# Position bias and causal mask of attention: two one-row matmuls per score chunk, or one VectorE addition of a loaded table

### What is the reference?

```python
xn = layernorm(x)
q = (xn @ Wq).reshape(b, s, 32, 128);  k, v = split(xn @ Wkv)     # one K/V head of 128
scores = einsum('bqhd,bkd->bhqk', q, k) * 128**-0.5
bias = slopes[h] * (k_pos - q_pos)          # slopes[h] = 2**(-(h+1)/4)
attn = softmax(where(k_pos <= q_pos, scores + bias, -inf))
out = x + einsum('bhqk,bkd->bqhd', attn, v).reshape(b, s, 4096) @ Wo + ffn(xn)
# ffn: 64 experts of rank 8, gate by top 16 of 64; (z * gate) @ B.T * 2
```

### Which lines change?

The two bias matmuls per score chunk and the addition of the triangular mask to the last 128 columns go. A table `ab` of bias and mask (128 x 2176 float32 for each head) is loaded instead of the row of 2 x 2176, and VectorE adds its slice to every score chunk, out of PSUM into a float32 row buffer in SBUF (`vsp`). One exponential over the whole row (up to 2048 columns) takes the place of one for each chunk, and gives the whole sum, so the `reduce_sum` goes. Heads with narrow windows (the first nine) use buffers of 1024 columns and hold back the transposes and value products by two pairs, not one. The buffer of the probabilities is released after the value products. Every transpose raises the semaphore, not only the last of a group. The table is loaded from SyncE's queue, the row before from GpSimd's. The buffers of the output stage move behind the row buffers.

```diff
     v_xstage2 = [scratch[:, 0:4096]]
     v_xnstage = astream[:, 4096:8192]
-    v_brow = scratch[0:1, 4096:6272].bitcast(BF16)
+    v_sp = [scratch[:, 0:2048], scratch[:, 2048:4096]]
+    v_ab = scratch[:, 4096:6272]
     v_un = [astream[:, s * 2048:(s + 1) * 2048] for s in range(4)]
     v_ut = [scratch[:, 6272:6528].bitcast(BF16), scratch[:, 6528:6784].bitcast(BF16)]
-    v_xrd = [scratch[:, 0:512], scratch[:, 512:1024]]
-    v_ost = [scratch[:, 1024:1536], scratch[:, 1536:2048]]
+    v_xrd = [scratch[:, 4096:4608], scratch[:, 4608:5120]]
+    v_ost = [scratch[:, 5120:5632], scratch[:, 5632:6144]]
...
-        p.need("gpsimd", ("abbuf",))
-        ab_ds = p.op("gpsimd", lambda E: E.dma_start(
-            out=v_brow, in_=dbh[0:1].rearrange("h a b -> h (a b)")),
-            inc="dsab", incby=16)
+        for sem in ("dsr0", "dsr1", "do0", "do1"):
+            p.wait("sync", sem, p.cur(sem))
+        p.need("sync", ("abbuf",))
+        ab_ds = p.op("sync", lambda E: E.dma_start(out=v_ab, in_=dab[0]),
+                     inc="dsab", incby=16)
         scnt = 0
         for h in range(H):
             qdrain_through(h // 2)
-            p.wait("tensor", "dsab", ab_ds)
-            p.wait("tensor", "dv", dv_ones)
-            hb = h % 2
-            p.wait("vector", "dv", dv_eps)
-            p.need("vector", ("bq", hb))
-            dv_bq = p.op("vector", lambda E, sl=SLOPES[h], b=hb: E.tensor_scalar(
-                c_bq[b], ioc[:], -sl, -40.0, ALU.mult, ALU.add), inc="dv")
-            p.wait("vector", "dgp", ld_ioc)
-            p.wait("scalar", "dv", dv_bq)
+            p.wait("vector", "dsab", ab_ds)
             W = WIN[h]
+            narrow = (W + 255) <= 1024
+            if h > 0 and (narrow != ((WIN[h - 1] + 255) <= 1024)):
+                while tv_pend:
+                    emit_tv(tv_pend.pop(0))
+            wh = 1024 if narrow else 2048
+            nun = 8192 // wh
+            nsp = 4096 // wh
+            lag = 2 if narrow else 1
             qt_info = []
             for qt in range(NT):
                 q0 = tok0 + qt * 128
                 kb_lo = max(0, ((q0 - W) // 128) * 128) if q0 - W > 0 else 0
                 qt_info.append((q0, kb_lo, q0 + 128 - kb_lo))
-            last_bias_pe = None
+            last_tt_dv = None
             if h == 0:
                 un_ready = {}
+                un_view = {}
                 tv_pend = []
+
...
-                                         ss=qt % 4, oo=off: E.transpose(
+                                         uv=un_view[(hh_, qt)], oo=off: E.transpose(
                                 ps_t[b][:, col:col + 128],
-                                v_un[ss][:, oo:oo + 128], ident[:]),
-                                inc="pe" if on == len(ops) - 1 else None)
+                                uv[:, oo:oo + 128], ident[:]), inc="pe")
                             last_tp_qt[qt] = pe_tp
...
-                p.release(("un", (2 * g_) % 4), "pe",
-                          last_tp_qt.get(2 * g_, pe_av_last))
-                p.release(("un", (2 * g_ + 1) % 4), "pe",
-                          last_tp_qt.get(2 * g_ + 1, pe_av_last))
+                for qtr in (2 * g_, 2 * g_ + 1):
+                    uv = un_view[(hh_, qtr)]
+                    b0 = uv.offset // 1024
+                    nb = uv.shape[-1] // 1024
+                    for blk in range(b0, b0 + nb):
+                        p.release(("unb", blk), "pe", pe_av_last)
...
                     nch = (L + 511) // 512
-                    us = qt % 4
+                    spar = qt % nsp
+                    us = qt % nun
+                    vsp = scratch[:, spar * wh:spar * wh + wh]
+                    vun = astream[:, us * wh:us * wh + wh]
+                    un_view[(h, qt)] = vun
+                    for blk in range(spar * wh // 1024, (spar + 1) * wh // 1024):
+                        p.need("vector", ("spb", blk))
                     p.wait("tensor", "dv", qevac[(h, qt // 4)])
-                    exp_last_ac = None
                     for ci in range(nch):
                         colw = min(512, L - ci * 512)
                         bank = scnt % 2
                         scnt += 1
                         p.need("tensor", ("ps_s", bank))
-                        broff = kb_lo - q0 + S + ci * 512
-                        p.op("tensor", lambda E, b=bank, hh=h, qq=qt, k0=kb_lo,
-                             cc=ci, w=colw: E.matmul(
+                        pe_sc = p.op("tensor", lambda E, b=bank, hh=h, qq=qt, k0=kb_lo,
+                                     cc=ci, w=colw: E.matmul(
                             ps_s[b][:, 0:w], QC[:, hh, qq * 128:(qq + 1) * 128],
                             kT[:, k0 + cc * 512: k0 + cc * 512 + w],
-                            start=True, stop=False), inc="pe")
-                        p.op("tensor", lambda E, b=bank, bo=broff, w=colw: E.matmul(
-                            ps_s[b][:, 0:w], onesr[:], v_brow[:, bo:bo + w],
-                            start=False, stop=False))
-                        pe_sc = p.op("tensor", lambda E, b=bank, bo=broff + 2176, w=colw:
-                                     E.matmul(
-                            ps_s[b][:, 0:w], onesr[:], v_brow[:, bo:bo + w],
-                            start=False, stop=True), inc="pe")
-                        last_bias_pe = pe_sc
-                        gate_sem, gate_val = "pe", pe_sc
-                        if ci == nch - 1:
-                            dcol = (L - 128) - ci * 512
-                            p.wait("vector", "pe", pe_sc)
-                            gate_val = p.op("vector", lambda E, b=bank, dc=dcol:
-                                            E.tensor_tensor(
-                                ps_s[b][:, dc:dc + 128], ps_s[b][:, dc:dc + 128],
-                                tri[:], ALU.add), inc="dv")
-                            gate_sem = "dv"
-                        p.wait("scalar", gate_sem, gate_val)
-                        p.need("scalar", ("un", us))
-                        exp_last_ac = p.op("scalar", lambda E, b=bank, ss=us, cc=ci,
-                                           w=colw, bb=hb: E.activation(
-                            v_un[ss][:, cc * 512:cc * 512 + w], ps_s[b][:, 0:w], AF.Exp,
-                            bias=c_bq[bb], accum_out=c_zc(ss, cc)), inc="ac")
-                        p.release(("ps_s", bank), "ac", exp_last_ac)
-                    p.release(("bq", hb), "ac", exp_last_ac)
-                    p.wait("vector", "ac", exp_last_ac)
-                    dv_z = p.op("vector", lambda E, ss=us, n=nch: E.reduce_sum(
-                        c_Z[ss], cols[:, 24 + ss * 4:24 + ss * 4 + n], axis=AX.X),
-                        inc="dv")
-                    p.wait("vector", "dv", dv_z)
+                            start=True, stop=True), inc="pe")
+                        p.wait("vector", "pe", pe_sc)
+                        aboff = kb_lo - q0 + S + ci * 512
+                        dv_tt = p.op("vector", lambda E, b=bank, cc=ci, w=colw, vv=vsp,
+                                     ao=aboff: E.tensor_tensor(
+                                         vv[:, cc * 512:cc * 512 + w],
+                                         ps_s[b][:, 0:w], v_ab[:, ao:ao + w], ALU.add),
+                                     inc="dv")
+                        p.release(("ps_s", bank), "dv", dv_tt)
+                        last_tt_dv = dv_tt
+                    p.wait("scalar", "dv", last_tt_dv)
+                    for blk in range(us * wh // 1024, (us + 1) * wh // 1024):
+                        p.need("scalar", ("unb", blk))
+                    ac_exp = p.op("scalar", lambda E, uv=vun, vv=vsp, ss=us, LL=L:
+                                  E.activation(
+                        uv[:, 0:LL], vv[:, 0:LL], AF.Exp,
+                        bias=c_negB, accum_out=c_Z[ss]), inc="ac")
+                    for blk in range(spar * wh // 1024, (spar + 1) * wh // 1024):
+                        p.release(("spb", blk), "ac", ac_exp)
+                    p.wait("vector", "ac", ac_exp)
                     dv_rz = p.op("vector", lambda E, ss=us: E.reciprocal(c_rz[ss], c_Z[ss]),
                                  inc="dv")
                     p.wait("vector", "dv", dv_rz)
-                    un_ready[(h, qt)] = p.op("vector", lambda E, ss=us, LL=L:
+                    un_ready[(h, qt)] = p.op("vector", lambda E, uv=vun, ss=us, LL=L:
                                              E.tensor_scalar_mul(
-                        v_un[ss][:, 0:LL], v_un[ss][:, 0:LL], c_rz[ss]), inc="dv")
+                        uv[:, 0:LL], uv[:, 0:LL], c_rz[ss]), inc="dv")
                 tv_pend.append((h, g, qt_info))
-                if len(tv_pend) > 1:
+                if len(tv_pend) > lag:
                     emit_tv(tv_pend.pop(0))
             if h == H - 1:
                 while tv_pend:
                     emit_tv(tv_pend.pop(0))
```

(96 more changed lines are left out.)

### Where does the old version spend its time?

How to read it: one execution, slowest core, us unless ns; L and a number is a source line. 1 busy time by engine, 2 the same in 40 slices (tenths; PEclk the granted TensorE clock), 3 DMA queues, 4 the chain that set the end, 5 groups by cost and what they waited for, 6 DMA issues and landing times.

```text
span 5693.0 us, 55930 instructions; the slowest of 8 cores (5602.7 to 5693.0 us)
## 1 busy us (share of the span) xinstructions
PE 4391.4 (77%) x19392; PEld 1848.5 (32%) x19392; DVE 1142.3 (20%) x3506; ACT 1275.1 (22%) x3136; POOL 201.0 (4%) x238
## 2 busy tenths in 40 slices
PE   1676677777766599964776778888888888889999
PEld 1332222322222244432322333333333333334444
DVE  4211212211223200023112222221222222220000
ACT  4001112112233200012011223333334444440000
POOL 0000000000000000000000000000000000000000
PEclk9887777777755599986877777777675556568889
DMA  5342222112100267733422221121110000043554
GB/s 127 47 53 27 30 30 30 19 27 30 15 1 1 34 129 151 151 93 96 59 30 30 30 30 16 15 30 16 15 16 1 1 1 1 1 67 89 122 126 100
DMA packets 286062, 268.64 MB, mean 47 GB/s; under 512 B 28736, under 2 KB 250960, under 8 KB 283744
## 3 DMA queue, kind: packets, MB, share of 16 engines
q0 software_dynamic: 246624, 164.39, 20.8%
q1 hardware_dynamic: 20736, 67.12, 3.9%
q10 hardware_dynamic: 18432, 33.56, 1.5%
HBM read 395.79 MB, written 33.55 MB: 75 GB/s over the span
## 4 chain that ended last, share of the span: by engine, by line
PE 65%; DVE 9%; DMA 9%; ACT 9%; issue 7%; DVEq 1%; ACTq 0%; POOL 0%; SPq 0%; POOLq 0%
PE ps_a L436 18%; PE ps_a L697 16%; PE ps_c L567 7%; PE ps_s L604 6%; ACT astream L624 6%; PE ps_s L600 5%; DMA wstream<-wq 4%; PE ps_s L608 4%; PE ps_t L531 3%; DMA scratch<-x 2%; DVE scratch L541 2%; PE ps_a L702 2%; DVE ps_s L617 2%; DVE cols L206 1%; ACT scratch L544 1%
## 5 line engine op out<-in xcount | busy, mean ns | idle before, releaser
L436 PE MATMUL ps_a<-xnT,wstream 128*128 128x512 bf16 x4096 | 1075.2, 429 | 109.0 <-DMA wstream<-wq 108.9
L624 ACT ACTIVATE astream<-ps_s,cols 128x512 bf16<-128x512 f32 (+3 forms) x1088 | 666.8, 613 | 2037.9 <-DVE ps_s L617 1048.6
L567 PE MATMUL ps_c<-scratch,vT 128*128 128x256 bf16 x1959 | 554.8, 387 | 731.4 <-DVE scratch L541 324.8
L697 PE MATMUL ps_a<-xnT,QC 128*128 128x512 bf16 x4096 | 957.4, 395 | 34.9 <-DMA wstream<-bwt 34.0
L436 PEld LDWEIGHTS ps_a<-xnT,wstream 128*128 128x128 bf16 x4096 | 445.1, 109 | 711.2 <-issue 346.6
L697 PEld LDWEIGHTS ps_a<-xnT,QC 128*128 128x128 bf16 x4096 | 412.8, 101 | 558.0 <-issue 201.2
L600 PE MATMUL ps_s<-kT,QC 128*128 128x512 bf16 (+3 forms) x1088 | 488.5, 449 | 71.3 <-ACT astream L624 69.2
L608 PE MATMUL ps_s<-scratch,onesr 1*128 1x512 bf16 (+3 forms) x1088 | 502.6, 462 | 0.0
L531 PE MATMUL ps_t<-identsb,astream 128*128 128x128 bf16 x3593 | 497.3, 294 | 0.0
L604 PE MATMUL ps_s<-scratch,onesr 1*128 1x512 bf16 (+3 forms) x1088 | 489.3, 450 | 0.0
L567 PEld LDWEIGHTS ps_c<-scratch,vT 128*128 128x128 bf16 x1959 | 168.5, 115 | 912.8 <-issue 899.5
(11 more groups left out here) (73 smaller groups left out, 1602.8 us busy)
## 6 DMA issues: line engine op xcount, KB each, us to landing
wstream<-wq POOLq DMA_DIRECT2D x64, 1024.0 KB, 13.6
xnT<-wo POOLq DMA_DIRECT2D x64, 1024.0 KB, 22.4
scratch<-x SPq DMA_DIRECT2D x16, 2048.0 KB, 7.9
scratch<-x SPq DMA_DIRECT2D x128, 256.0 KB, 4.3
out<-scratch ACTq DMA_DIRECT2D x128, 256.0 KB, 4.4
astream<-awt POOLq DMA_DIRECT2D x16, 1024.0 KB, 10.9
wstream<-bwt POOLq DMA_DIRECT2D x16, 512.0 KB, 32.9
wstream<-wkv POOLq DMA_DIRECT2D x4, 1024.0 KB, 12.7
```

The source lines that it names most:

```text
L436: E.matmul(ps_a[b][:], wq_half_view[hh][:, kk % 16, mm * 128:(mm + 1) * 128], xnT[:, kk, t2 * 512:(t2 + 1) * 512], start=(kk == 0), stop=( ...
L567: E.matmul(ps_c[b][:, 0:256], vT[:, jj * 128:(jj + 1) * 128], u[:, c0:c0 + 256], start=st, stop=fin), inc="pe")
L624: w=colw, bb=hb: E.activation(v_un[ss][:, cc * 512:cc * 512 + w], ps_s[b][:, 0:w], AF.Exp, bias=c_bq[bb], accum_out=c_zc(ss, cc)), inc="ac")
L697: p.op("tensor", lambda E, b=bank, kk=k, pp=par, tt=t: E.matmul(ps_a[b][:], QC[:, kk, tt * 128:(tt + 1) * 128], wo_view[pp][:, kk, :], sta ...
```

### What were the times without the change?

| what | value |
|---|---|
| time, two runs | 5632.03 and 5868.93 us (median 5750.48) |
| profiled execution: time / span of its slowest core | 5694.56 / 5693.0 us |
| spans of the 8 cores | 5602.7 to 5693.0 us |
| mean granted TensorE clock of that core | 0.744 of full speed |
| TensorE matmul busy | 4391.4 us (77%) |
| VectorE busy | 1142.3 us (20%) |
| ScalarE busy | 1275.1 us (22%) |
| chain that ended last, by engine | PE 65%, DVE 9%, DMA 9%, ACT 9%, issue 7% |
| query projections L436, 4096 matmuls | 1075.2 us busy, 429 ns each |
| value products L567 | 554.8 us busy, 731.4 us idle before |
| read from HBM | 395.79 MB, 75 GB/s over the span |

### What did the forecast say?

TensorE paced late tiles before; VectorE's serial chain would take over at about the same pace. Savings and losses over 256 pairs summed to 30 to 60 us off some 5690 us: forecast 5640 us, range 5480 to 5830 us.

### Did it help?

Run time went down by 2.4%.

The changed kernel took 5514.78 us (median; 5510.91 us at best), the kernel before 5756.12 us (5632.03 us at best). Without the runs in which one die ran at a lower clock, the ratio is 0.9757, with a 95% interval of 0.9714 to 0.9799: 2.4% faster. Fastest against fastest it is 121 us, 2.2%.

What follows compares the result with a forecast made beforehand.

Steps and rivals of the forecast that it cites:

- within 2%: Whole kernel: time within 2% of before, chance 0.46, beside 0.28 for faster and 0.26 for slower by over 2%.
- should hide behind the previous head's value products: Attention, each head's bias load: its 1.1 MB should be hidden by the previous head's value products.
- The trade of matmuls for additions: Attention score chunks: 992 us of bias matmuls leave TensorE, some 650 us of additions go to VectorE; the 992 don't come back.
- pace of such a tile: Attention, late tile of 1920 keys: 5.9 us through VectorE's chain after, beside 5.71 us at TensorE's pace before.
- The longer wait at the end of a pair: Attention, end of each tile pair: a wait already there before gets somewhat longer; no separate size given.
- Per pair of tiles: Attention: 0.5 to 1.5 us saved with long rows at low clock; nothing or 0.5 us lost with 600 to 1000 keys at high clock.
- The sum of 30 to 60 us: Attention, over all 256 tile pairs: 30 to 60 us saved in all, of some 5690 us.
- The rival on the slower side: VectorE's serial chain costs 0.7 us more per high-clock tile, more query projections at 1.2 GHz: about 5850 us; chance 0.26 (slower by over 2%).

### Why was the prediction right in direction and short in size?

The forecast was 5640 us, 30 to 60 us below before, in a range of 5480 to 5830 us, with "within 2%" as the likeliest outcome. The kernel took 5514.8 us, 2.4% faster. That is inside the range, but the gain was about 120 us (118 us by the medians of cores 4 to 7), twice to four times the forecast, and most of it came from a part that the forecast had counted as nothing. So it was the width of the range that held the result, not the sum. The 5640 us were also counted from the 5690 us of the profiled run, in which two cores ran the last stage 55 us longer at a lower clock (570.8 beside 515.3 us); the fastest run of before, 5632.03 us, lay below the forecast already.

**The main cause.** The larger part of the gain is the queue from which the bias is loaded. In the kernel before, each head's bias row is issued by GpSimd and has to wait until the last bias matmul of the head has freed the single buffer; the weights that GpSimd issues behind it wait with it. With that load alone moved to SyncE's queue, and the bias still made by matmuls, the span fell from 5619.2 to 5550.0 us (medians of cores 4 to 7), and to 5544.2 us in a second run, about 70 of the 118 us. In the other direction, with the changed kernel's table load put back on GpSimd's queue and the first x tile of chunk 1 loaded late again, as before, it rose from 5501.0 to 5597.5 us, of which the x tile accounts for some 10. With the row moved alone, the gain appears as 25.3 us of waiting for the first output weights, which went to zero, and as some 20 us in each attention stage, where core 4 waited 16.7 and 18.3 us less for query weights. The Trainium skill, "DMA: Bandwidth & Descriptors", section "Anatomy of one DMA — SWDGE (gpsimd) path", says that a semaphore wait happens on the issuing sequencer before dispatch. The trace agrees, as GpSimd idled 33.72 us for its row and issued the weights 0.48 us after it. The same page, section "Issuing engines are not separate DMA queues", says that issuing from several engines saves only the sequencer's time, usually small. Here that time held a wait, and was worth 70 us; the measurement decides.

**The step that failed** is the sentence that the bias load "should hide behind the previous head's value products". The load itself nearly does hide (1.1 MB lands in 5.0 us, and VectorE waited 15.7 us for it in all on core 4). But the forecast asked only whether the load would come late, not what stood behind it in GpSimd's order. The diff showed the change of queue, and the page of before showed 108.9 us of TensorE waiting for the query weights `wq`.

**The trade of matmuls for additions** was read rightly in the main, and its size was near. Forecast was that the 992 us of matmuls do not come back as time, as VectorE's chain for a tile (additions, wait for the exponential, scaling) takes TensorE's place as the pace. Leaving the bias matmuls out with nothing in their place gave 445 us, and with the additions in their place and the loads as before only about 22 us were left, so the new chain takes back some 420 us. In these 22 us are also the whole-row exponential and the later value products of the narrow heads, of which none was run alone. The terms of the forecast: additions forecast at 650 us, measured 608.9; exponential of 1920 columns 1.9 us, measured 1.89; pace of such a tile 5.9 us, measured 5.77. The longer wait at the end of a pair, forecast too, is there: TensorE's idle time before the value products rose from 732.4 to 1101.0 us (core 4).

Per pair of tiles the forecast was 0.5 to 1.5 us saved with long rows at the low clock, and up to 0.5 us lost with rows of 600 to 1000 keys at the high clock. In the 12 last heads of each chunk, which have no query projections, core 4 went from 405.9 to 374.0 and from 805.2 to 768.8 us, which is 0.66 and 0.76 us saved per pair. In heads 8 to 19 it went from 721.1 to 733.6 and from 972.2 to 992.2 us, but the moved load helps there and hides a part of the loss. With the load on GpSimd's queue in both kernels these heads took 721.1 and 737.7 us, and 972.2 and 994.6 us; with it on SyncE's queue in both they took 716.7 and 733.6 us, and 959.7 and 992.2 us. That is a loss of 0.35 us per pair in chunk 0 and of 0.47 and 0.68 us in chunk 1, whose rows reach up to 2048 keys, so up to 0.5 us was somewhat too little there. The sum of 30 to 60 us lies above the 22 us that the runs show, as those middle heads lose much of what the last ones gain.

**That VectorE's order gives the gain back** is shown by a run, and not only argued. With nothing changed but the place of the first tile's reciprocal and scaling, behind the second tile's additions, the changed kernel fell by 427 us to 5087.9 us. VectorE's wait for the exponentials fell from 684.2 to 186.0 us over the kernel (core 4), while the 1088 additions stayed at 593 ns each. The cost was the wait of VectorE for an exponential that it did not need yet, not the additions. TensorE's mean granted clock rose from 0.765 to 0.795 of full speed in the same run, and its query matmuls went from 427 to 421 ns, so some of the 427 us comes through the clock; no run separates that part.

**The early first x tile** was not in the forecast. The change also lets SyncE load chunk 1's first x tile before all of chunk 0's output is stored. That is worth some 8 to 10 us: with it alone undone the changed kernel took 5524.3 us.

**The rival on the slower side**, colder query projections and 0.7 us more on each tile, did not come: on core 4 their matmul took 427 ns in both kernels, and the mean granted clock of the cores 4 to 7 was no lower (0.765 to 0.769 after, 0.746 to 0.755 before). The loss per tile in the middle heads stayed under 0.35 us on average.

### What carries over to other kernels?

When a diff moves a load to another engine's queue, look at what stands behind that load in the old queue. Here a load that waited for a buffer held up every later load of its engine, and a prefetch that was free to start showed only as "idle, then two issues in a row" in the issuing engine's timeline. When work moves from the busiest engine to an idle one, write down that engine's whole order for one tile: a wait for another engine in the middle of it can cost as much as the work itself. Here moving that one wait later gained more than three times what the change did.

### What did the runs show of the hardware?

In the profile of before, the granted clock of cores 2 and 3 stood at 0.81 of full speed for some 300 us of the last output stage, while cores 0 and 1 of the same die had 1.00 there. The stretch from 5240 to 5300 us, on core 3 and then on core 4 (busy us and counts of PE, PEld, DVE, ACT and POOL, the granted clock, DMA share, GB/s):

```profile
5240.00:5300.00 60.00, 60.00 (x230) 24.91 (x229) 4.84 (x7) 0.00 (x0) 4.26 (x5) 0.81 0.47 102
```

```profile
5240.00:5300.00 60.00, 59.68 (x274) 27.20 (x278) 5.53 (x8) 0.00 (x0) 4.28 (x5) 1.00 0.66 139
```

Core 3 did 230 matmuls where core 4 did 274, with TensorE busy all the time on both, and its last stage took 570.8 in place of 515.3 us. The value lies between the two levels of 1.2 and 2.4 GHz. The Trainium skill, "TensorE: Matmul & The Clock Gate", section "Seeing it yourself", describes a peak-current limiter that takes the whole die to 13/16 of the clock, 0.81. The value agrees, but the trace has it on two cores of the die and not on all four.
